# Selective scan without padded columns: the carried state enters through one fused VectorE instruction, the copy into PSUM moves to ScalarE

### Which function is being tuned?

```python
def step(h, inp):
    u_t, d_t, b_t, c_t = inp
    dA = jnp.exp(d_t[..., None] * A)
    dBu = (d_t * u_t)[..., None] * b_t[:, None, :]
    h = dA * h + dBu
    y = jnp.einsum('bdn,bn->bd', h, c_t)
    return (h, y)
...
_, ys = jax.lax.scan(step, h0, xs)
y = ys.transpose(1, 0, 2)
return y + u * D_skip
```

### Which lines change?

The padded columns go: rows have 256 columns, and the scan covers 8x256. Column 0 of the decays stays zero, which resets the scan at each row; the decays are made for columns 1 to 255. For column 0 ScalarE makes 16 decays in one small instruction, GpSimd multiplies them by the kept state and puts the products behind delta*u in the same buffer, and ScalarE copies all 272 columns into PSUM. One VectorE instruction then writes column 0 of all 8 rows, B*delta*u plus decay*state; the multiplication covers columns 1 to 255. VectorE no longer copies delta*u. Its waits change order, so that the one on its own instruction before comes last. Indices shift by one where the padding was.

```diff
-        du = [arena.take(TC) for _ in range(2)]
-        dA = [arena.take(HN * SEG) for _ in range(2)]
-        hb = [arena.take(HN * SEG) for _ in range(4)]
+        du = [arena.take(TC + NS) for _ in range(2)]
+        dA = [arena.take(HN * TC) for _ in range(2)]
+        hb = [arena.take(HN * TC) for _ in range(4)]
+        first_dA = [arena.take(NS) for _ in range(2)]
...
-        du_ps = banks[:, 5 * 512 - TC:5 * 512]
+        du_ps, carried_ps = bank[4][:, 0:TC], bank[4][:, TC:TC + NS]
+        du_carried_ps = bank[4][:, 0:TC + NS]
...
-                pool.tensor_tensor(du[c % 2], delta[b][:, c, :], u_t[r], ALU.mult).then_inc(sem("B_du"), 1)
+                pool.tensor_tensor(du[c % 2][:, 0:TC], delta[b][:, c, :], u_t[r], ALU.mult).then_inc(sem("B_du"), 1)
+                pool.wait_ge(sem("B_first_decays"), n + 1)
+                at_least(pool, sem("B_state_kept"), 2 * (n + 1 - NB * CI))
+                pool.tensor_tensor(du[c % 2][:, TC:TC + NS], first_dA[c % 2], state[:, b, c, :], ALU.mult)\
+                    .then_inc(sem("B_first_made"), 1)
...
-                    ins = act.activation(seg(dA[h])[:, n, 1:SEG], delta[b][:, c, :], ACT.Exp,
+                    ins = act.activation(seg(dA[h])[:, n, 1:TC], delta[b][:, c, 1:TC], ACT.Exp,
...
+            def first_decays(q, b, c):
+
+                n = NB * CI * q + CI * b + c
+                if c in (0, HC):
+                    act.wait_ge(sem("B_delta_made"), 2 * (2 * q + b) + 1 + c // HC)
+                at_least(act, sem("B_first_made"), n - 1)
+                act.activation(first_dA[c % 2], A_neg[:, c * NS:(c + 1) * NS], ACT.Exp, scale=delta[b][:, c, 0:1])\
+                    .then_inc(sem("B_first_decays"), 1)
+
+            def move_du(q, b, c):
+
+                n = NB * CI * q + CI * b + c
+                act.wait_ge(sem("B_first_made"), n + 1)
+                act.wait_ge(sem("B_du"), n + 1)
+                at_least(act, sem("B_started"), 2 * n)
+                act.activation(du_carried_ps, du[c % 2], ACT.Copy).then_inc(sem("B_du_moved"), 1)
...
                         decays(q, b, c, h)
+                        if h == 0:
+                            move_du(q, b, c)
+                        elif c < CI - 1:
+                            first_decays(q, b, c + 1)
+                        elif not last:
+                            first_decays(*after(q, b), 0)
...
-            def move_du(q, b, c):
-
-                n = NB * CI * q + CI * b + c
-                dve.wait_ge(sem("B_du"), n + 1)
-                at_least(dve, sem("B_started"), 2 * n)
-                dve.tensor_tensor(du_ps, one.broadcast_to([P, TC]), du[c % 2], ALU.mult)\
-                    .then_inc(sem("B_du_moved"), 1)
...
-                at_least(dve, sem("B_scanned"), m)
-                at_least(dve, sem("B_state_kept"), m + 1 - 2 * NB * CI)
-                dve.tensor_tensor(dbu[:, :, 0], one.broadcast_to([P, HN]), state[:, b, c, h * HN:(h + 1) * HN],
-                                  ALU.mult).then_inc(sem("B_carried"), 1)
                 if h == 0:
                     dve.wait_ge(sem("B_du_moved"), n + 1)
-                dve.tensor_tensor(dbu[:, :, 1:SEG],
-                                  du_ps.rearrange("p (o t) -> p o t", o=1).broadcast_to([P, HN, TC]),
-                                  Brep[b][:, h * HN:(h + 1) * HN, :], ALU.mult).then_inc(sem("B_started"), 1)
+                at_least(dve, sem("B_scanned"), m)
+                states = slice(h * HN, (h + 1) * HN)
+                dve.scalar_tensor_tensor(out=dbu[:, :, 0], in0=Brep[b][:, states, 0], scalar=du_ps[:, 0:1],
+                                         in1=carried_ps[:, states], op0=ALU.mult, op1=ALU.add)\
+                    .then_inc(sem("B_carried"), 1)
+                dve.tensor_tensor(dbu[:, :, 1:TC],
+                                  du_ps[:, 1:TC].rearrange("p (o t) -> p o t", o=1).broadcast_to([P, HN, TC - 1]),
+                                  Brep[b][:, states, 1:TC], ALU.mult).then_inc(sem("B_started"), 1)
...
                 dve.wait_ge(sem("B_carried"), m + 1)
+                dve.wait_ge(sem("B_decays"), m + 1)
                 dve.wait_ge(sem("B_started"), m + 1)
-                dve.wait_ge(sem("B_decays"), m + 1)
-
-                dve.tensor_tensor_scan(hb[(2 * c + h) % 4], dA[h], banks[:, 0:HN * SEG], 0.0, ALU.mult, ALU.add)\
+
+                dve.tensor_tensor_scan(hb[(2 * c + h) % 4], dA[h], banks[:, 0:HN * TC], 0.0, ALU.mult, ALU.add)\
                     .then_inc(sem("B_scanned"), 1)
...
-                            move_du(q, b, c + 1)
                             inputs(q, b, c + 1, 0)
```

More of the change, by code:

```diff
@@ L96, in metaformer_layer @@
     HN = NS // 2
-    SEG = TC + 1
     TT = TC // P
@@ L202, in metaformer_layer @@
         ln_c = [arena.take(TT) for _ in LN_CONSTANTS]
-        dbu = banks[:, 0:HN * SEG].rearrange("p (n t) -> p n t", n=HN)
-        one = banks[:, HN * SEG:HN * SEG + 1]
-        du_ps = banks[:, 5 * 512 - TC:5 * 512]
+        dbu = banks[:, 0:HN * TC].rearrange("p (n t) -> p n t", n=HN)
+        du_ps, carried_ps = bank[4][:, 0:TC], bank[4][:, TC:TC + NS]
+        du_carried_ps = bank[4][:, 0:TC + NS]
         yT_ps, y_ps = bank[5], bank[6][:, 0:TC]
@@ L235, in metaformer_layer @@
         LOG_STEPS = len(LOG_SQUARES) + 2
-        B_CONSTANTS = 6 + 2 * len(LOG_SQUARES) + 1 + len(LN_CONSTANTS)
+        B_CONSTANTS = 5 + 2 * len(LOG_SQUARES) + 1 + len(LN_CONSTANTS)
         DVE_STATS = (10, 12)
@@ L596, in times_c @@
                 pool.wait_ge(sem("B_state_kept"), m + 1)
-                hv = seg(hb[(2 * c + h) % 4])[:, :, 1:SEG]
+                hv = seg(hb[(2 * c + h) % 4])
                 pool.tensor_tensor(hv, hv, Crep[b][:, h * HN:(h + 1) * HN, :], ALU.mult)\
@@ L908, in keep_state @@
                 act.wait_ge(sem("B_scanned"), m + 1)
-                act.activation(state[:, b, c, h * HN:(h + 1) * HN], seg(hb[(2 * c + h) % 4])[:, :, TC], ACT.Copy)\
+                act.activation(state[:, b, c, h * HN:(h + 1) * HN], seg(hb[(2 * c + h) % 4])[:, :, TC - 1], ACT.Copy)\
                     .then_inc(sem("B_state_kept"), 1)
@@ L1035, in _ @@
                         square(0, 0, i, k)
+                    first_decays(0, 0, 0)
             for b in range(NB):
@@ L1210, in sums @@
                         ins = pe.matmul(yT_ps[:, a * P:(a + 1) * P],
-                                        seg(hb[(2 * c + h) % 4])[:, k, 1 + a * P:1 + (a + 1) * P], ident,
+                                        seg(hb[(2 * c + h) % 4])[:, k, a * P:(a + 1) * P], ident,
                                         start=False, stop=(h == 1 and k == HN - 1 and a == TT - 1),
@@ L1511, in _ @@
             dve.memset(log_c, -LOG_LEAD * LOG_ROOT).then_inc(sem("B_set_up"), 1)
-            dve.memset(one, 1.0).then_inc(sem("B_set_up"), 1)
             for t, value in zip(ln_c, LN_CONSTANTS):
@@ L1577, in group_b @@
                         elif c < CI - 1:
-                            move_du(q, b, c + 1)
                             inputs(q, b, c + 1, 0)
                         elif not last:
-                            move_du(*after(q, b), 0)
                             inputs(*after(q, b), 0, 0)
@@ L1586, in group_b @@
                                 aggregate(*before(q, b))
-            move_du(0, 0, 0)
             inputs(0, 0, 0, 0, True)
```

### What did one profiled run look like?

How to read it: one execution, slowest core, us unless ns; L and a number is a source line. 1 busy time by engine, 2 the same in 40 slices (tenths; PEclk the granted TensorE clock), 3 DMA queues, 4 the chain that set the end, 5 groups by cost and what they waited for, 6 DMA issues and landing times.

```text
span 6731.5 us, 83024 instructions
## 1 busy us (share of the span) xinstructions
PE 5280.1 (78%) x27178; PEld 4287.8 (64%) x27178; DVE 4892.8 (73%) x3802; ACT 3787.8 (56%) x8026; POOL 3641.7 (54%) x1871
## 2 busy tenths in 40 slices
PE   7999966676766676666767676765299999999999
PEld 5777745555555555555555555554288888888888
DVE  6666659999999999999999999997823323322332
ACT  3444447777777777777777777774023323332332
POOL 1111138888888888888888888885211111111111
PEclk9999976677777777777777777777699999999999
DMA  2333232222222222222222222222012212221220
GB/s 96 103 100 104 96 97 62 69 68 71 69 64 73 63 74 64 75 66 72 67 69 69 69 71 63 72 66 74 7 24 73 71 31 66 73 76 21 75 72 7
DMA packets 385307, 454.72 MB, mean 68 GB/s; under 512 B 30387, under 2 KB 312115, under 8 KB 384530
## 3 DMA queue, kind: packets, MB, share of 16 engines
q1 hardware_dynamic: 364946, 414.84, 21.4%
q0 software_dynamic: 20096, 36.68, 2.9%
HBM read 332.12 MB, written 122.88 MB: 68 GB/s over the span
## 4 chain that ended last, share of the span: by engine, by line
PE 28%; POOL 24%; issue 23%; DVE 9%; POOLq 1%; ACT 0%; DVEq 0%; DMA 0%; SPq 0%; ACTq 0%
POOL buffer L598 11%; POOL buffer L613 5%; PE banks L1392 4%; PE banks L1393 4%; PE banks L1394 4%; PE banks L1374 4%; PE banks L1376 4%; PE banks L1375 4%; DVE buffer L1552 3%; DVE banks L1541 3%; POOL buffer L630 2%; POOL buffer L606 2%; POOL buffer L588 2%; POOL buffer L618 2%; PE banks L1357 1%
## 5 line engine op out<-in xcount | busy, mean ns | idle before, releaser
L598 POOL TENSOR_TENSOR buffer<-buffer 128x2048 f32<-128x2048 f32 x512 | 2136.0, 4172 | 425.6 <-ACT buffer L909 423.9
L1552 DVE TENSOR_TENSOR_SCAN buffer<-buffer,banks 128x2056 f32<-128x2056 f32 x512 | 2271.1, 4436 | 52.4 <-DVE banks L1541 10.8
L1210 PE MATMUL banks<-buffer 128*128 128x128 f32 x8192 | 1536.6, 366 | 630.9 <-POOL buffer L598 629.6
L1210 PEld LDWEIGHTS banks<-buffer 128*128 128x128 f32 x8192 | 1397.5, 195 | 789.3 <-POOL buffer L598 773.9
L917 ACT ACTIVATE buffer<-buffer 128x256 f32<-128x256 f32 x4096 | 1683.6, 494 | 0.0
L1541 DVE TENSOR_TENSOR banks<-banks,buffer 128x2048 f32<-128x2048 f32 x512 | 1174.9, 2295 | 0.0
L763 POOL DMA_INDIRECT out_dram<-buffer x80 | 130.4, 1630 | 1578.2 <-DVE buffer L1829 1207.6
L1085 ACT ACTIVATE buffer<-banks,buffer 128x256 f32<-128x256 f32 (+1 forms) x640 | 296.6, 466 | 1194.4 <-PE banks L1376 1194.4
L1374 PE MATMUL banks<-buffer 128*128 128x256 f32 (+1 forms) x2560 | 713.3, 279 | 1.5 <-DVE buffer L1788 1.5
L1376 PE MATMUL banks<-buffer 128*128 128x256 f32 (+1 forms) x2560 | 713.0, 279 | 0.0
L1375 PE MATMUL banks<-buffer 128*128 128x256 f32 (+1 forms) x2560 | 712.4, 278 | 0.0
(11 more groups left out here) (207 smaller groups left out, 9096.4 us busy)
## 6 DMA issues: line engine op xcount, KB each, us to landing
buffer<-xdbl_d SPq DMA_DIRECT2D x256, 384.0 KB, 6.8
buffer<-in_w SPq DMA_DIRECT2D x64, 1024.0 KB, 7.6
z_d<-buffer SPq DMA_DIRECT2D x32, 1024.0 KB, 5.8
u_d<-buffer SPq DMA_DIRECT2D x32, 1024.0 KB, 5.9
buffer<-u_d SPq DMA_DIRECT2D x256, 128.0 KB, 2.2
buffer<-xdbl_d SPq DMA_DIRECT2D x128, 256.0 KB, 4.8
buffer<-z_d SPq DMA_DIRECT2D x256, 128.0 KB, 2.1
buffer<-in_x SPq DMA_DIRECT2D x32, 512.0 KB, 4.7
```

What stands on the lines that cost most here:

```text
L598: pool.tensor_tensor(hv, hv, Crep[b][:, h * HN:(h + 1) * HN, :], ALU.mult)\
L1210: ins = pe.matmul(yT_ps[:, a * P:(a + 1) * P], seg(hb[(2 * c + h) % 4])[:, k, 1 + a * P:1 + (a + 1) * P], ident, start=False, stop=(h == 1 ...
L1552: dve.tensor_tensor_scan(hb[(2 * c + h) % 4], dA[h], banks[:, 0:HN * SEG], 0.0, ALU.mult, ALU.add)\
```

### How fast was the old version?

| what | value |
|---|---|
| median of 3 runs | 6734.1 us (6732.92 to 6734.14) |
| profiled execution: its time, its span | 6733.19 us, 6731.5 us |
| scan, VectorE L1552, 128x2056 | x512, 4436 ns each |
| multiplication by B, VectorE L1541, 128x2048 | x512, 2295 ns each |
| copy of delta*u into PSUM, VectorE L1524, 128x256 | x229 between 1300 and 4600 us, 407 ns each |
| state into the padded column, VectorE L1537, 128x8 | x458 in the same stretch, 170 ns each |
| multiplication by C, GpSimd L598 | x512, 4172 ns each |
| decays, ScalarE L917 | x4096, 494 ns each |

### Faster or slower?

The edit saved 0.62% of the run time.

| | before | after |
|---|---|---|
| median, same chip | 6734.12 us (6732.92 to 6735.23, 4 runs) | 6692.47 us (6691.41 to 6692.93, 4 runs) |
| ratio, 95% interval | | 0.9938 [0.9921, 0.9955] |
| profiled execution: time, span | 6733.19, 6731.5 us | 6691.41, 6689.7 us |
| first scan starts at | 962.78 us | 970.62 us |
| first scan to last scan | 3677.0 us | 3628.0 us |

The kernel takes 41.65 us less. The scans together win 49.0 us, the start of their phase loses 7.8, and the rest stays as it was.

A forecast was written before the change was run, and what follows sets the result against it. The prediction took VectorE to bound the scans, between about 1.1 and 4.65 ms. Its terms, 38 for the copy, 13 for fewer columns, 20 for waits, less 5 for the fused instruction, gave 66 us off: 6668 us, between 6620 and 6708.

The forecast's parts named there:

- The copy: VectorE's copy of delta*u into PSUM, 0.41 us but partly hidden: its leaving saves 0.09 to 0.2 us a pair, likely 38 us.
- a half-step of 7.09 us: VectorE's half-step without the copy, 0.19 us idle behind its scan; the half-step with the copy, 7.18 us, should come to match.
- The shorter scan and multiplication: On VectorE, 8 columns fewer save 17 ns a scan and 9 ns a multiplication, 13 us over 512 half-steps.
- The waits: VectorE's reordered waits act on two gaps near 0.1 us in each half-step, 0.02 us saved for each, 20 us in all.
- The fused instruction: On VectorE, a small fused instruction replaces a small one; its two PSUM operands cost 5 us.
- what moves stays hidden: ScalarE gets about 0.6 us a pair, GpSimd about 0.2; both have room. If ScalarE's copy comes late, 6820 us.

### Why was the prediction right, and which of its terms were not?

The change was forecast to take 66 us off, all of it in the scans, with 6668 us as the likely time and 6620 to 6708 as the range. It took 49.0 us off the scans and 41.65 off the kernel (6734.12 to 6692.47), since the start of the phase got 7.8 longer. VectorE does bound the scans, and the main cause of the gain lies on it: it no longer copies delta*u into PSUM, and its small instruction behind the scan no longer waits for the kept state (GpSimd does that now). With the copy alone left out of the old kernel the scans took 34.9 us less. With the wait for the kept state alone put back into the new one, ahead of the scan's, the kernel took 39.8 us more, and stood at the old time (6732.23 us); 30 of these are a longer gap behind the scan, and 10 a delay at the loop's jump. The two won more than the change as a whole, because other parts of it gave back 49 us: a slower small instruction, the scan's waits in their new order, and the start. Of the 24 us by which the forecast was too high, the small instruction made 22 and the start 8; the other terms came out some 5 us better than forecast.

The scans' 49.0 us come out of these, from the runs that put one part back and from the traces' starts:

| part | us | from |
|---|---|---|
| copy gone from VectorE | -35 | left out alone: scans 3677.0 to 3642.2 us |
| small instruction without the wait for the kept state | -40 | gap behind the scan 0.123 us with the wait put back behind the scan's (and in the old kernel without its copy), 0.045 without it, x 511 |
| 8 columns fewer | -15 | scan 4436 to 4420, multiplication 2295 to 2281 ns, x 512 |
| fused instruction in place of a small write | +27 | multiplication 0.148 us behind its start, not 0.095 as in the old kernel without its copy, x 511 |
| scan's waits reordered | +14 | old order put back: 6692.47 to 6678.49 us |

Together -49, as measured, though each row is good to a microsecond or so.

Point by point:

- The copy was put at 0.41 us that is partly hidden, worth 0.09 to 0.2 us in each of 255 half-steps, 38 us in all. That holds, with 35 measured. The copy starts 0.09 us ahead of the scan's end and covers the 0.12 us in which the next instruction would wait for it; so its leaving is worth 0.126 us alone (7.195 to 7.069 us from scan to scan). The other 0.043 us that those half-steps won came with the rest of the change. The forecast compared with a half-step of 7.09 us that has 0.19 us idle behind its scan, as only 28 have; most took 7.02.
- The shorter scan and multiplication were put at 13 us, and are 15 by their durations.
- The waits were put at 20 us, as two gaps that a new order shortens. The total, 40 won and 14 lost, is close to that by luck, and the mechanism was another. Behind the scan it was no matter of order: the small instruction lost the wait for the kept state. With that wait back, ahead of the scan's or behind it, the gap is 0.103 or 0.123 us, without it 0.045. Ahead of the scan the new order costs 0.030 us. The two new orders in the old kernel made it no faster (6740.11 against 6734.3 us).
- Both gaps follow the place that the compiled program gives to the wait that ends last, and the order in the source isn't that place. Over all eight kernels, each with its trace, the gap behind the scan is 0.035 us where the small instruction itself carries the scan's wait, with one wait or with two; it is 0.104 where that wait stands on a sequencer step ahead and another wait on the instruction, and 0.123 where it stands on a register step; a few other arrangements leave 0.09 to 0.20. The gap ahead of the scan is 0.089 where the multiplication's wait comes second in its step of two, and 0.132 where it comes first.
- The fused instruction was taken at 5 us. This is the term that missed most: it lasts 239 ns where the small write lasted 170, the multiplication starts behind it, and 511 times 0.053 us are 27.
- That what moves stays hidden was right in the steady run. Between 1300 and 4600 us ScalarE's copy waits 39 us in all for GpSimd's small product, and no idle time of VectorE names ScalarE or GpSimd as the one that ended it. The forecast left out the start: there no slack exists, ScalarE's first small exponential stood 4.93 us waiting for GpSimd with other work behind it, and the first scan came at 970.6 us where it had come at 962.8. With that exponential moved back, and the first copy ahead of the first decays, the kernel took 6683.94 us, 8.5 less.

Padding and copy hang together. Rows of 257 columns reach 8 columns past the fourth PSUM bank into the one that holds delta*u, which VectorE's scan reads. The Trainium skill's page PSUM — Partial Sum Buffer, section "PSUM bank collisions raise a hardware error", says that two engines must not be in one bank on the same partitions at once. No run here shows that: none has ScalarE's copy together with the padded rows.

What stays open: why the compiled program puts the waits where it does. No run moved a wait in it with the source unchanged, so that its place costs the time is read from the traces and not tested by itself. Nor is it shown why the extra wait also delays one scan at each jump of the loop, some 10 us in all.

### What carries over to other kernels?

When a bound engine's small instruction goes, count the time from start to start of what stood around it, not its duration: 0.41 us of copy were worth 0.13 to 0.17. Where an instruction waits for one that has just ended on its engine, look in the trace for the step that carries this wait in the compiled program, and for what is left to do behind it; the gap was 0.07 to 0.09 us shorter here where the instruction itself carried it. The order in the source didn't tell that: try each reordering by itself, and read the trace again. Having another engine wait for the same thing is one way to bring it about. Look at the first pass apart: a list that is hidden in the steady run can stand in line at the start.

### What did the runs show of the hardware?

- VectorE's small instruction started 0.035 us behind the end of the scan it waits for where it carried that wait itself (448 of 511 half-steps in the change, half of them with a second, earlier wait). It started 0.104 us behind where a sequencer step ahead carried it (478 of 511 with the wait for the kept state added ahead of the scan's), and 0.123 us behind where a register step did (196 of the 256 half-steps without the copy in the kernel before).
- A sequencer step with two waits left 0.132 us between multiplication and scan with the multiplication's wait first, and 0.089 us with it second.
- In the two kernels with the wait for the kept state added to the changed kernel, VectorE's sequencer had no record for 2.7 to 3.0 us behind the jump back in its loop; in the other six it was 0.2 us. The cause wasn't isolated.
- GpSimd's product of 128x2048 floats took 4171 to 4172 ns in the three traces with result rows 257 columns apart (the kernel before, without its copy, and with the new orders alone) and 4536 to 4539 ns in the five with rows of 256. What in the layout or its neighbours does that was not isolated. The Trainium skill's GPSIMD Engine Reference, section "Elementwise — side-by-side cycle accounting", gives 4497 ns for an addition of 2048 floats; the rows of 256 agree with it to 1%, and those of 257 were faster.
